# Hand-written order at both ends, first maxima by group, last projection in two parts, causal mask of the maxima on VectorE

## The chip, the core and the metric

One core of one Trainium2 chip. Time is device microseconds (us) of one execution, the median of three runs.

## The reference, cut

Adaptive layer norm, causal attention with 16 query heads and one key/value head, then a mixture of 8 experts of which 2 are taken, on x of shape (2, 1024, 128) in float32.

```python
h = _layernorm(x) * (1 + ca) + sa          # sa..gb: rows of silu(c) @ wmod; |ga|, |gb| at least 0.25
q, (k, v) = h @ Wq, split(h @ Wkv)         # 16 heads of 64; one k and v for all
q, k = rope(q) * 64 ** -0.5, rope(k)
sim = where(causal, -max, q @ k.T)
attn = softmax(sim - max(sim))
x = x + ga * ((attn @ v) @ Wo)
h = _layernorm(x) * (1 + cb) + sb
comb = top-2 softmax weights of h @ gate_w.T
x = x + gb * sum(comb[e] * (h @ expert_w[e].T + expert_b[e]) for e in range(8))
```

## The kernel before

The rows are cut into 8 tiles of 128 for each of 2 batches, which makes 16 parts; each part has two groups of 8 heads (32 groups), and a group goes through one key block of 128 after another ("unit": shift and scores on TensorE, exponential on ScalarE, running sum on GpSimd), then multiplies with v ("pv"). Ahead of a part's units, TensorE computes its scores once more in another layout ("max"), and VectorE reduces them to the row maxima that the units subtract. The causal mask of these maxima is added in PSUM by small bf16 matmuls of TensorE. All engines follow one list of stages, `ORDER`, each taking its own share of it in that order. Four PSUM buffers of two banks are handed out in turn, so a stage waits for the reader of the stage four places ahead. In the last groups the second tile's experts, the last pv and the last projection are interleaved by hand.

Of the kernel before, what the change touches and what calls it, by code (L numbers as in the profile page):

```python
# [7 lines left out]
HEADS, DH = 16, 64  # L8
# [86 lines left out]
def rank(stage):  # L95


    name = stage[0]
    return {"sums": 0, "rT": 1, "wo": 1, "kv": 2, "stats1": 3, "stats2": 3, "norm1T": 4, "norm2T": 4, "router": 4, "combT": 4,
            "top": 5, "bias": 5, "expert": 6, "mix": 6, "q": 8, "mod": 8, "rope": 8, "max": 9}[name]  # L100


def program_order():

    order = [("silu",), ("stats1", 0), ("mod", 0), ("stats1", 1), ("norm1", 0), ("norm1T", 0), ("tab", 0), ("kv", 0),
             ("q0", 0), ("q0", 1), ("cast0", 0), ("norm1", 1), ("q0", 2), ("q0", 3), ("cast0", 1)]
    order += [("max", 0, m) for m in range(len(max_jobs(0)))]
    order += [("norm1T", 1), ("tab", 1), ("mT", 0), ("cast", 1)]
# [9 lines left out]
    for p in range(PARTS - 1):  # L118
# [4 lines left out]
    for p in range(1, PARTS):  # L123
        jobs = [("max", p, m) for m in range(len(max_jobs(p)))]
        where = [2 * p - 2] if p <= 2 else [2 * p - 3, 2 * p - 2]
        for n, G in enumerate(where):
            mine = jobs[len(jobs) * n // len(where):len(jobs) * (n + 1) // len(where)]
            most = len(key_blocks(G)) if G >= 4 else len(mine)
            during[G] += mine[:most]
            before[G] += mine[most:]  # L130
        at(after, 2 * p - 2, "mT", p)
    at(before, 0, "kv", 1)
    at(before, 0, "q", 1, 0)
    at(after, 0, "rope", 1, 0)
    at(before, 1, "q", 1, 1)
    at(before, 1, "mod", 1)
    at(after, 1, "rope", 1, 1)
    at(after, 1, "gates")
    at(after, 1, "cast", 2)
    at(after, 2, "cast", 3)  # L140
    at(after, 1, "scale_wo")
    at(after, 2, "scale_we")
    for t in range(2, TILES):
        at(before, 4 * t - 10 if t > 2 else 0, "stats1", t)
        if t > 2:
            at(between, 4 * t - 9, "norm1", t)
            at(before, 4 * t - 9, "norm1T", t)
        else:
            at(after, 0, "norm1", t)
            at(after, 0, "norm1T", t)  # L150
        at(after, 4 * t - 8, "tab", t)
        at(before, 4 * t - 7, "kv", t)
        at(before, 4 * t - 6, "q", t, 0)
        at(before, 4 * t - 6, "rope", t, 0)
        at(after, 4 * t - 5, "cast", 2 * t)
        at(before, 4 * t - 4, "q", t, 1)
        at(before, 4 * t - 4, "rope", t, 1)
        at(after, 4 * t - 3, "cast", 2 * t + 1)
# [26 lines left out]
    for G in range(GROUPS):  # L185
        n, jobs, small = len(key_blocks(G)), during[G], between[G]
        gaps = max(n - 1, 1)
        for i in range(n):
# [10 lines left out]
    order += [("top", 7, k) for k in range(2)] + [("mix", 6, 1, 0, 4)]  # L199
    order += [("top", 7, k) for k in range(2, TOPS)] + [("mix", 6, 1, 4, EXPERTS)]  # L200
    order += [("norm2T", 8), ("combT", 7), ("router", 8), ("bias", 7), ("expert", 7, 0), ("expert", 7, 1)]
    order += [("top", 8, k) for k in range(4)]
    for k in range(4):
        order += [("mix", 7, 0, 2 * k, 2 * k + 2), ("top", 8, 4 + k)]
    return order + [("combT", 8), ("bias", 8), ("mix", 7, 1, 0, EXPERTS)]


# [13 lines left out]
def ledger():  # L221


    at, turn = {}, 0
    signals, frees, last = [0] * BUFFERS, [0] * BUFFERS, [None] * BUFFERS
    for stage in ORDER:
        if stage[0] in FILLS:
            at[stage] = (turn, signals[turn], frees[turn], last[turn])
            signals[turn] += FILLS[stage[0]]
            frees[turn] += stage[0] != "unit"  # L230
            last[turn] = stage
            turn = (turn + 1) % BUFFERS
    return at
# [16 lines left out]
def build(nc, x, wq, wkv, wo, gate, expert_w, expert_b, c_t, wmod,  # L250
# [5 lines left out]
    with ctx:  # L256
# [19 lines left out]
        half_f = sb("half_f", [T, 2, 2, T])  # L276
        ident_half = sb("ident_half", [T, 2, T], bf16)
        mask_half = sb("mask_half", [T, 2, T], bf16)
# [67 lines left out]
        loaded = {n: sem(f"loaded_{n}") for n in ("x0", "x1", "c", "mod0", "mod1", "back", "ident", "halves", "wkv", "wq0", "wq1", "wo", "we", "late")}  # L346
        rows_loaded = [sem("rows_loaded0"), sem("rows_loaded1")]
        wq_turned = sem("wq_turned")
# [3 lines left out]
        masks_ready = sem("masks_ready")  # L352
# [45 lines left out]
        def _(sp):  # L398
# [21 lines left out]
            for n, src in enumerate((ident, mask)):  # L420
                for e in range(2):
                    sp.dma_start(half_f[e * DH:(e + 1) * DH, n], src.rearrange("(h r) k -> r h k", r=DH))\
                        .then_inc(loaded["halves"], 16)
# [32 lines left out]
        def _(pe):  # L456
# [9 lines left out]
            def unit(G, i):  # L466
                p, g, kb, u = G // 2, G % 2, key_blocks(G)[i], FIRST_UNIT[G] + i
                j, b = divmod(p, 2)
                if i == 0:
                    wait_taken(pe, ("mT", p))  # L470
# [42 lines left out]
            def scores_for_max(p, m):  # L513
# [7 lines left out]
                if m == 0:  # L521
                    pe.wait_ge(k_cast, j + 1)
                    if p == 0:
                        pe.wait_ge(masks_ready, 1)
                to, filled = take(("max", p, m))
                width = c1 - c0
                last_chunk = c1 == (j + 1) * T
                for n, i in enumerate(range(i0, i1)):
                    for e in range(2):
# [3 lines left out]
                                                start=True, stop=not last_chunk)  # L533
                    if last_chunk:

                        for half in range(2):
                            for e in range(2):
                                rows = slice(e * DH, (e + 1) * DH)
                                at = e * BANK + (n + 1) * width
                                last = nc.tensor.matmul(to[:, at - T + half * DH:at], ident_half[rows, half, :],  # L540
                                                        mask_half[rows, half, half * DH:T], start=False, stop=(half == 1))
                last.then_inc(filled, 1)

            def stage_(stage):
# [49 lines left out]
                elif name == "q0":  # L594

                    i = stage[1]
                    if i % 2 == 0:
                        pe.wait_ge(loaded[f"wq{i // 2}"], 16)
                    if i == 0:
                        pe.wait_ge(loaded["back"], 32)  # L600
# [20 lines left out]
                elif name == "mT":  # L621
                    p = stage[1]
                    if len(max_jobs(p)) > PAIRS:
                        pe.wait_ge(max_ready, p - 7)
                    else:
                        wait_taken(pe, ("max", p, len(max_jobs(p)) - 1))
# [37 lines left out]
                elif name == "wo":  # L664
                    p = stage[1]
                    b = p % 2
                    if p == 0:
                        pe.wait_ge(wo_scaled, 1)
                    to, filled = take(stage)
                    for n in range(PAIRS):  # L670
                        if p < PARTS - 1 and n == 0:
                            wait_taken(pe, ("rT", p, 0, 2))
                        elif p == PARTS - 1 and n % 4 == 0:
                            wait_taken(pe, ("rT", p, n // 4, n // 4 + 1))
                        pair = 4 * (n // 4) + 2 * (n % 2) + n // 2 % 2
                        last = nc.tensor.matmul(to[:, 0:DIM], oT[:, p % 2, n, :], wo_g[:, b, pair, :],  # L676
                                                start=(n == 0), stop=(n == PAIRS - 1))
                    last.then_inc(filled, 1)
# [27 lines left out]
                elif name == "bias":  # L706
# [3 lines left out]
                    if n == 0:  # L710
                        pe.wait_ge(we_scaled, 1)
# [26 lines left out]
        def _(act):  # L738
# [13 lines left out]
            for h in range(2):  # L752
                act.dma_start(wq_back[:].rearrange("p (n s d) -> p n s d", s=2, d=HALF)[:, :, h, :],
                              wq.rearrange("p (n s d) -> p n s d", s=2, d=HALF)[:, :, 1 - h, :]).then_inc(loaded["back"], 16)
            act.dma_start(wmod_sb[:, 2 * DIM:6 * DIM], wmod[:, 2 * DIM:6 * DIM]).then_inc(loaded["mod1"], 16)

            def exponential(G, i):
# [8 lines left out]
                elif u == RING - 2:  # L766
                    act.wait_ge(wo_scaled, 1)
                elif u == RING - 1:
                    act.wait_ge(we_scaled, 1)
# [90 lines left out]
            for stage in ORDER:  # L860
# [4 lines left out]
                if stage == ("kv", 0):  # L865
                    act.wait_ge(loaded["halves"], 64)
                    nc.scalar.copy(ident_half[:], half_f[:, 0])
                    nc.scalar.activation(mask_half[:], half_f[:, 1], ACT.Copy, scale=-1.0).then_inc(masks_ready, 1)
                elif stage == ("tab", 1):
# [13 lines left out]
        def _(dve):  # L883
# [7 lines left out]
            def maximum(p, m):  # L891
# [6 lines left out]
                    .rearrange("p e (n c) -> p e n c", c=width)  # L898
                if len(max_jobs(p)) > PAIRS:
# [18 lines left out]
            def stage_(stage):  # L918
# [13 lines left out]
                elif name == "mod":  # L932
# [4 lines left out]
                    else:  # L937
# [11 lines left out]
                            .then_inc(gates_ready, 1)  # L949
                elif name == "kv":  # L950
# [9 lines left out]
                elif name == "q0":  # L960
                    i = stage[1]
                    if i >= 2:
# [23 lines left out]
                elif name == "mT":  # L986
                    p = stage[1]
# [3 lines left out]
                    nc.vector.tensor_tensor(shift[:, p % 2], from_[:, 0:T].unsqueeze(1).to_broadcast([T, PAIRS, T]),  # L991
                                            pick[:].unsqueeze(2).to_broadcast([T, PAIRS, T]), ALU.mult)\
# [20 lines left out]
                elif name == "wo":  # L1013
# [276 lines left out]
```

## Time and profile before

| | us |
|---|---|
| median of 3 runs (lowest to highest) | 576.13 (575.24 to 579.45) |
| the profiled execution: its own time / span of its trace | 575.91 / 574.2 |
| busy in the span: TensorE, VectorE, ScalarE, GpSimd | 534.2, 363.5, 225.6, 366.0 |

Busy us in stretches of the span (TensorE, VectorE, GpSimd) and the clock granted to TensorE, as a share of full speed:

| stretch | TensorE | VectorE | GpSimd | clock |
|---|---|---|---|---|
| 10 to 15 | 2.80 | 0.00 | 0.00 | 1.00 |
| 15 to 25 | 10.00 | 5.33 | 4.47 | 1.00 |
| 25 to 30 | 2.71 | 2.34 | 1.34 | 0.79 |
| 30 to 35 | 3.64 | 1.69 | 0.00 | 0.50 |
| 35 to 40 | 5.00 | 2.45 | 1.10 | 0.50 |
| 40 to 45 | 4.47 | 2.02 | 2.04 | 0.85 |
| 45 to 50 | 2.30 | 2.99 | 1.93 | 0.84 |
| 60 to 70 | 8.55 | 8.31 | 8.99 | 1.00 |
| 70 to 80 | 5.98 | 4.94 | 8.71 | 0.95 |
| 540 to 550 | 10.00 | 7.30 | 1.64 | 1.00 |
| 555 to 560 | 3.69 | 2.85 | 1.19 | 1.00 |
| 560 to 565 | 3.27 | 3.90 | 0.45 | 0.88 |
| 565 to 570 | 3.59 | 2.82 | 0.45 | 0.78 |

A stretch of 10 us in which TensorE is busy 10.00 is filled; where all engines are short of it, they wait for each other or for a transfer. The first unit's matmuls begin at 32.33 us.

### The profile page before, as it was taken

What the parts mean: (1) busy time and instruction counts of PE and PEld (TensorE: products, weight loads), DVE (VectorE), ACT (ScalarE), POOL (GpSimd) and SP (SyncE); (2) the same over time, 40 slices, a digit from 0 to 9 for tenths busy, and PEclk for the clock granted to TensorE, in tenths of its full rate; (3) what the DMA queues carried; (4) which work ended last, traced back from release to release, by engine and by line L of the source; (5) the groups of instructions that cost most, each with busy time, mean ns of one, the idle gap of its engine ahead of it and who ended that gap; (6) DMA issues with size and microseconds to landing.
All of it is one profiled execution on the core that took longest, in us unless ns stands there. A gap on an engine that the chain in (4) does not pass through costs nothing.

```text
span 574.2 us, 12353 instructions
## 1 busy us (share of the span) xinstructions
PE 534.2 (93%) x5092; PEld 402.1 (70%) x5092; DVE 363.5 (63%) x645; ACT 225.6 (39%) x331; POOL 366.0 (64%) x266
## 2 busy tenths in 40 slices
PE   2897879999999999999999999999999999989984
PEld 1775657777677777787778867877776777776752
DVE  1444836867877877676768668756856764618535
ACT  2243342452434344543245424451542462471410
POOL 2413756556657676667877679678886976864610
PEclk9958989999999999999999999999999999999997
DMA  9601211112010201010010100100100000000000
GB/s 175 162 18 43 51 38 45 22 30 56 6 42 1 56 7 42 2 38 6 6 38 2 38 5 3 42 1 6 33 6 7 1 1 2 2 6 6 2 5 14
DMA packets 30518, 15.31 MB, mean 27 GB/s; under 512 B 20472, under 2 KB 26368, under 8 KB 30464
## 3 DMA queue, kind: packets, MB, share of 16 engines
q1 hardware_dynamic: 25088, 13.59, 10.2%
q10 hardware_dynamic: 5376, 0.95, 1.2%
q8 instruction: 40, 0.66, 0.5%
q14 instruction: 14, 0.11, 0.1%
HBM read 6.14 MB, written 1.05 MB: 13 GB/s over the span
## 4 chain that ended last, share of the span: by engine, by line
PE 78%; DVE 7%; POOL 2%; issue 2%; ACT 2%; DMA 0%; POOLq 0%; DVEq 0%; ACTq 0%
PE X L507 21%; PE X L482 20%; PE X L476 7%; PE X L532 6%; PE X L676 5%; PE X L721 4%; PE X L618 4%; PE X L660 3%; PE X L638 2%; PE X L540 2%; DVE max_neg L903 1%; DVE oT L1008 1%; PE X L588 1%; POOL we_g L1191 1%; ACT P L770 1%
## 5 line engine op out<-in xcount | busy, mean ns | idle before, releaser
L1174 POOL TENSOR_TENSOR P_sum<-P_sum,P 128x1024 f32<-128x1024 f32 x74 | 176.3, 2382 | 10.6
L770 ACT ACTIVATE P<-X 128x1024 f32<-128x1024 f32 x144 | 146.8, 1022 | 62.3 <-PE X L482 60.7
L900 DVE TENSOR_REDUCE max_part<-X 128x2 f32<-128x1024 f32 (+3 forms) x108 | 126.7, 1184 | 50.7 <-PE X L540 31.0
L482 PE MATMUL X<-qT,kT 64*128 64x256 f32 x1152 | 151.3, 380 | 0.0
L507 PE MATMUL X<-P,v_sb 128*64 128x256 f32 x1120 | 127.7, 382 | 0.0
L482 PEld LDWEIGHTS X<-qT,kT 64*128 64x128 f32 x1152 | 114.1, 189 | 14.1
L507 PEld LDWEIGHTS X<-P,v_sb 128*64 128x64 f32 x1120 | 77.7, 137 | 42.5 <-issue 4.9
L532 PE MATMUL X<-k_r,q_r 64*128 64x512 f32 (+3 forms) x384 | 92.4, 489 | 2.3 <-ACT q_r L818 2.3
L1164 POOL TENSOR_SCALAR_AFFINE_SELECT P<-P 128x1024 f32<-128x1024 f32 x28 | 30.7, 1096 | 94.9 <-ACT P L770 94.9
L832 ACT COPY o_raw<-X 128x512 f32<-128x512 f32 x32 | 18.8, 586 | 167.6 <-PE X L507 167.6
L476 PE MATMUL X<-shift,ones_r 64*128 64x512 f32 x288 | 70.3, 474 | 4.4 <-DVE shift L991 1.6
L1171 POOL TENSOR_TENSOR P_sum<-P 128x1024 f32<-128x1024 f32 x28 | 66.1, 2362 | 11.9 <-ACT P L770 11.1
L903 DVE TENSOR_REDUCE max_neg<-X 128x2 f32<-128x768 f32 (+3 forms) x44 | 48.7, 1123 | 30.6 <-PE X L540 30.6
L1008 DVE TENSOR_TENSOR oT<-o_raw,X 128x512 f32<-128x512 f32 x32 | 20.6, 684 | 45.4 <-PE X L660 38.6
L532 PEld LDWEIGHTS X<-k_r,q_r 64*128 64x128 f32 x384 | 38.9, 194 | 11.6 <-issue 4.5
L1224 POOL TENSOR_TENSOR q_cos<-q_cos,q_sin 128x1024 f32<-128x1024 f32 x14 | 33.0, 2358 | 15.8 <-DVE q_sin L982 15.7
L476 PEld LDWEIGHTS X<-shift,ones_r 64*128 64x128 f32 x288 | 29.0, 188 | 15.8 <-issue 7.1
L540 PE MATMUL X<-mask_half,ident_half 64*128 64x128 bf16 (+1 forms) x512 | 34.7, 215 | 0.0
L676 PE MATMUL X<-wo_g,oT 128*128 128x128 f32 x256 | 32.8, 281 | 0.7 <-ACT o_raw L832 0.7
L676 PEld LDWEIGHTS X<-wo_g,oT 128*128 128x128 f32 x256 | 29.8, 191 | 4.9 <-ACT P L770 1.7
L721 PE MATMUL X<-we_g,h2T 128*128 128x512 f32 x64 | 32.2, 631 | 0.0
L618 PEld LDWEIGHTS X<-h1T,wq_sb 128*128 128x128 f32 x224 | 26.8, 194 | 2.6 <-issue 2.1
(118 smaller groups left out, 556.0 us busy)
## 6 DMA issues: line engine op xcount, KB each, us to landing
qT<-q_cos SPq DMA_DIRECT2D x112, 64.0 KB, 2.0
rows<-sin_k_dram SPq DMA_DIRECT2D x24, 64.0 KB, 2.3
out_dram<-out_sb SPq DMA_DIRECT2D x16, 64.0 KB, 1.6
x_sb<-x_dram SPq DMA_DIRECT2D x2, 384.0 KB, 7.0
rows<-cos_k_dram SPq DMA_DIRECT2D x8, 64.0 KB, 2.3
P<-wq_dram SPq DMA_DIRECT2D x2, 256.0 KB, 4.1
P<-wq_dram ACTq DMA_DIRECT2D x2, 256.0 KB, 7.2
P<-wo_dram SPq DMA_DIRECT2D x1, 512.0 KB, 8.5
```

The source lines that it names most:

```text
L476: nc.tensor.matmul(to[:, e * BANK:(e + 1) * BANK], ones_r[rows, :], shift[rows, p % 2, 4 * g:4 * g + 4, :].rearrange("p n t -> p (n t)"), ...
L482: last = nc.tensor.matmul(to[:, e * BANK + c * 2 * T:e * BANK + (c + 1) * 2 * T], kT[rows, b, kb * T:(kb + 1) * T], qT[rows, j % 2, b, c, ...
L507: last = nc.tensor.matmul(to[e * DH:(e + 1) * DH, c * 2 * T:(c + 1) * 2 * T], v_sb[:, b, kb, :], source[:, e * BANK + c * 2 * T:e * BANK + ...
L532: last = nc.tensor.matmul(to[:, at:at + width], q_r[rows, p % 2, i // 2 % 2, 2 * (i // 4) + i % 2, :], k_r[rows, b, c0:c1], start=True, st ...
L618: last = nc.tensor.matmul(to[:, at:at + T], wq_sb[:, quad, half].rearrange("p c d -> p (c d)"), h1T[:, t % 2, b, :], start=True, stop=True)
L676: last = nc.tensor.matmul(to[:, 0:DIM], oT[:, p % 2, n, :], wo_g[:, b, pair, :], start=(n == 0), stop=(n == PAIRS - 1))
L721: nc.tensor.matmul(to[:, half * BANK:(half + 1) * BANK], h2T[:, t % 2, b, :], we_g[:, b, 4 * half:4 * half + 4, :].rearrange("p e d -> p ( ...
L770: nc.scalar.activation(P[u % RING][:], X[AT["unit", G, i][0]][:], ACT.Exp, scale=SCALE).then_inc(probs, 1)
L900: nc.vector.tensor_reduce(max_part[:, int(c0 > 0), :, i0:i1], chunks, AX.X, ALU.max)\
L903: nc.vector.tensor_reduce(max_neg[:, p % 2, :, i0:i1], chunks, AX.X, ALU.max, negate=True)\
L1171: nc.gpsimd.tensor_tensor(total, P[(u - 1) % RING][:], P[u % RING][:], ALU.add).then_inc(summed, 1)
L1174: nc.gpsimd.tensor_tensor(total, total, P[u % RING][:], ALU.add).then_inc(summed, 1)
```

## The change

- Causal mask of the maxima: the bf16 mask matmuls and their half-size operands go. VectorE subtracts the mask (128x128, 3e38 above the diagonal) in place in PSUM from the last key chunk of each job, waits for that, and then reduces as before. 88 such subtractions cover the 16 parts: 8 of 1024 elements a partition, 16 of 512, 64 of 256.
- The start (groups 0 to 3) follows a list of its own. The half-swapped copy of Wq, so far two strided loads issued by ScalarE, is made by four copies of VectorE from the Wq already loaded; the load of wmod's second part moves from ScalarE's queue to SyncE's. The first part's maxima are transposed and spread for each group by itself, so that group 0's units need only its own.
- The scaling of the output and expert weights by the gates, one stage each on GpSimd, is split by batch, and the experts' is moved from group 2 to groups 4 and 5.
- The end: the last tile's batch 0 has its router and top-2 ahead of the last part of pv; the last projection is done in two halves, the first ahead of batch 0's transposition of the router weights, and the order of what follows is rewritten. Fourteen stages of the end get a fixed PSUM buffer (`HOMES`) where the others go on in turn.

```diff
+def early_order():
+    order = [("silu",), ("stats1", 0), ("mod", 0), ("stats1", 1), ("back",), ("norm1", 0), ("norm1T", 0), ("tab", 0),
+             ("q0", 0), ("norm1", 1), ("q0", 1), ("kv", 0), ("cast0", 0), ("q0", 2), ("max", 0, 0), ("norm1T", 1),
+             ("tab", 1), ("turn",), ("mT", 0, 0, 1), ("q0", 3), ("unit", 0, 0), ("cast0", 1), ("kv", 1), ("q", 1, 0),
+             ("rope", 1, 0), ("max", 0, 1), ("cast", 1), ("mT", 0, 1, 2), ("max", 1, 0), ("max", 1, 1), ("unit", 1, 0),
+             ("pv", 0), ("q", 1, 1), ("mT", 1, 0, 2), ("mod", 1), ("unit", 2, 0), ("pv", 1), ("unit", 3, 0), ("stats1", 2),
...
-    order += [("norm2", 7), ("sums", 15, 1, 2), ("pv_more", 31, 1), ("norm2T", 7), ("pv_more", 31, 2),
-              ("rT", 15, 1, 2), ("pv_more", 31, 3), ("take", 15), ("wo", 15), ("stats2", 8), ("router", 7), ("expert", 6, 1),
-              ("norm2", 8)]
...
+    order += [("norm2", 7), ("sums", 15, 1, 2), ("pv_more", 31, 1), ("norm2T", 7), ("rT", 15, 1, 2), ("pv_more", 31, 2),
+              ("router", 7)]
+    order += [("top", 7, k) for k in range(TOPS)]
+    order += [("pv_more", 31, 3), ("wo", 15), ("combT", 7), ("take", 15), ("wo_more", 15), ("stats2", 8), ("bias", 7),
+              ("expert", 6, 1), ("mix", 6, 1, 0, EXPERTS), ("norm2", 8), ("expert", 7, 0), ("norm2T", 8),
+              ("mix", 7, 0, 0, 4), ("router", 8), ("expert", 7, 1)]
+    order += [("top", 8, k) for k in range(4)]
...
-                    if last_chunk:
-
-                        for half in range(2):
-                            for e in range(2):
-                                rows = slice(e * DH, (e + 1) * DH)
-                                at = e * BANK + (n + 1) * width
-                                last = nc.tensor.matmul(to[:, at - T + half * DH:at], ident_half[rows, half, :],
-                                                        mask_half[rows, half, half * DH:T], start=False, stop=(half == 1))
...
-            for h in range(2):
-                act.dma_start(wq_back[:].rearrange("p (n s d) -> p n s d", s=2, d=HALF)[:, :, h, :],
-                              wq.rearrange("p (n s d) -> p n s d", s=2, d=HALF)[:, :, 1 - h, :]).then_inc(loaded["back"], 16)
-            act.dma_start(wmod_sb[:, 2 * DIM:6 * DIM], wmod[:, 2 * DIM:6 * DIM]).then_inc(loaded["mod1"], 16)
...
+                if c1 == (j + 1) * T:
+                    if (p, m) == (0, 0):
+                        dve.wait_ge(loaded["mask"], 16)
+                    later = chunks[:, :, :, width - T:width]
+                    link(nc.vector.tensor_tensor(later, later, mask_sb[:].unsqueeze(1).unsqueeze(1).to_broadcast([T, 2, n, T]),
+                                                 ALU.subtract))
...
+                elif name == "back":
+
+                    for h in range(2):
+                        dve.wait_ge(loaded[f"wq{h}"], 16)
+                        own, back = (w[:, h * BANK:(h + 1) * BANK].rearrange("p (n s d) -> p n s d", s=2, d=HALF)
+                                     for w in (wq_raw, wq_back))
+                        for half in range(2):
+                            last = nc.vector.tensor_copy(back[:, :, half, :], own[:, :, 1 - half, :])
+                        last.then_inc(wq_backward, 1)
```

## Rows read from the trace of the kernel before

**Rows 1.** The page's chain by line, then its costliest groups (mean of one, idle before).

```profile
PE X L507 21%; PE X L482 20%; PE X L476 7%; PE X L532 6%; PE X L676 5%; PE X L721 4%; PE X L618 4%; PE X L660 3%; PE X L638 2%; PE X L540 2%; DVE max_neg L903 1%; DVE oT L1008 1%; PE X L588 1%; POOL we_g L1191 1%; ACT P L770 1%
...
L1008 DVE TENSOR_TENSOR oT<-o_raw,X 128x512 f32<-128x512 f32 x32 | 20.6, 684 | 45.4 <-PE X L660 38.6
...
L540 PE MATMUL X<-mask_half,ident_half 64*128 64x128 bf16 (+1 forms) x512 | 34.7, 215 | 0.0
```

**Rows 2.** The timeline of the first 75 us: start, length, engine, line.

```profile
8.28 2.90 ACTq L755 DMA_DIRECT2D wmod_sb<-wmod_dram  x1
...
11.22 0.88 ACT L774 ACTIVATE normed<-x_sb,minus_mean,rstd 128x128 f32<-128x128 f32 x2 [7.92 <-issue]
```

**Rows 3.** The chain of waits of the last 20 us: start, length, engine, line.

```profile
554.37 2.07 PE X L676 x16
...
559.25 0.29 ACT e_sorted L856 x2
...
560.75 0.04 DVE comb L1066
```

More of the change, by code:

```diff
@@ L98, in rank @@
     name = stage[0]
-    return {"sums": 0, "rT": 1, "wo": 1, "kv": 2, "stats1": 3, "stats2": 3, "norm1T": 4, "norm2T": 4, "router": 4, "combT": 4,
+    return {"sums": 0, "mT": 0, "rT": 1, "wo": 1, "kv": 2, "stats1": 3, "stats2": 3, "norm1T": 4, "norm2T": 4, "router": 4, "combT": 4,
             "top": 5, "bias": 5, "expert": 6, "mix": 6, "q": 8, "mod": 8, "rope": 8, "max": 9}[name]
+def early_order():
[4 more added lines that the diff above has]
+             ("pv", 0), ("q", 1, 1), ("mT", 1, 0, 2), ("mod", 1), ("unit", 2, 0), ("pv", 1), ("unit", 3, 0), ("stats1", 2),
+             ("norm1", 2), ("gates",), ("rope", 1, 1), ("pv", 2), ("sums", 0, 0, 2), ("norm1T", 2), ("tab", 2), ("cast", 2),
+             ("scale_wo", 0), ("pv", 3), ("rT", 0, 0, 2), ("kv", 2)]
+    order += [("max", 2, m) for m in range(len(max_jobs(2)))]
+    return order + [("mT", 2, 0, 2), ("cast", 3), ("scale_wo", 1), ("wo", 0)]
 def program_order():
[L105 to L108, printed above, removed]
+    order = early_order()
     during = {G: [] for G in range(GROUPS)}
@@ L115, in at @@
         where[G].append(stage)
-    for p in range(PARTS - 1):
+    for p in range(1, PARTS - 1):
         at(before, 2 * p + 2, "sums", p, 0, 2)
@@ L121, in program_order @@
         at(before, 2 * p + 3, "wo", p)
-    for p in range(1, PARTS):
+    for p in range(3, PARTS):
         jobs = [("max", p, m) for m in range(len(max_jobs(p)))]
-        where = [2 * p - 2] if p <= 2 else [2 * p - 3, 2 * p - 2]
+        where = [4] if p == 3 else [6, 7] if p == 4 else [2 * p - 3, 2 * p - 2]
         for n, G in enumerate(where):
             mine = jobs[len(jobs) * n // len(where):len(jobs) * (n + 1) // len(where)]
-            most = len(key_blocks(G)) if G >= 4 else len(mine)
+            most = len(key_blocks(G))
@@ L129, in program_order @@
             during[G] += mine[:most]
             before[G] += mine[most:]
[L131 to L142, printed above, removed]
+        at(after, where[-1], "mT", p, 0, 2)
+    at(after, 4, "scale_we", 0)
@@ L143, in program_order @@
+    at(after, 5, "scale_we", 1)
     for t in range(2, TILES):
-        at(before, 4 * t - 10 if t > 2 else 0, "stats1", t)
         if t > 2:
[L146 to L155, printed above, removed]
@@ L156, in program_order @@
-        at(before, 4 * t - 4, "q", t, 1)
-        at(before, 4 * t - 4, "rope", t, 1)
-        at(after, 4 * t - 3, "cast", 2 * t + 1)
+            at(before, max(4 * t - 10, 4), "stats1", t)
+            if t > 3:
+                at(between, 4 * t - 9, "norm1", t)
+                at(before, 4 * t - 9, "norm1T", t)
+            else:
+                at(after, 4, "norm1", t)
+                at(after, 4, "norm1T", t)
+            at(after, 4 * t - 8, "tab", t)
+            at(before, 4 * t - 7, "kv", t)
@@ L159, in program_order @@
+        G0, G1 = max(4 * t - 6, 4), max(4 * t - 4, 5)
+        at(before, G0, "q", t, 0)
+        at(before, G0, "rope", t, 0)
+        at(after, max(4 * t - 5, 5), "cast", 2 * t)
+        at(before, G1, "q", t, 1)
+        at(before, G1, "rope", t, 1)
+        at(after, max(4 * t - 3, 6), "cast", 2 * t + 1)
     for t in range(TILES - 1):
@@ L184, in program_order @@
     at(after, 30, "sums", 15, 0, 1)
-    for G in range(GROUPS):
+    for G in range(4, GROUPS):
         n, jobs, small = len(key_blocks(G)), during[G], between[G]
@@ L227, in ledger @@
         if stage[0] in FILLS:
[L228 to L232, printed above, removed]
+            x = turn
+            if stage in HOMES:
+                x = (at["pv", GROUPS - 1][0] + HOMES[stage]) % BUFFERS
+            else:
+                turn = (turn + 1) % BUFFERS
+            at[stage] = (x, signals[x], frees[x], last[x])
+            signals[x] += FILLS[stage[0]]
+            frees[x] += stage[0] != "unit"
+            last[x] = stage
     return at
@@ L344, in build @@
         X = [ctx.enter_context(nc.psum_tensor(f"X{i}", [T, N], f32)) for i in range(BUFFERS)]
-        loaded = {n: sem(f"loaded_{n}") for n in ("x0", "x1", "c", "mod0", "mod1", "back", "ident", "halves", "wkv", "wq0", "wq1", "wo", "we", "late")}
+        loaded = {n: sem(f"loaded_{n}") for n in ("x0", "x1", "c", "mod0", "mod1", "ident", "mask", "wkv", "wq0", "wq1", "wo", "we", "late")}
         rows_loaded = [sem("rows_loaded0"), sem("rows_loaded1")]
-        wq_turned = sem("wq_turned")
+        wq_turned, wq_backward = sem("wq_turned"), sem("wq_backward")
         pick_ready, q_first = sem("pick_ready"), sem("q_first")
@@ L419, in _ @@
             table_rows(1)
-            for n, src in enumerate((ident, mask)):
-                for e in range(2):
-                    sp.dma_start(half_f[e * DH:(e + 1) * DH, n], src.rearrange("(h r) k -> r h k", r=DH))\
-                        .then_inc(loaded["halves"], 16)
+            sp.dma_start(mask_sb[:], mask).then_inc(loaded["mask"], 16)
+            sp.dma_start(wmod_sb[:, 2 * DIM:6 * DIM], wmod[:, 2 * DIM:6 * DIM]).then_inc(loaded["mod1"], 16)
             for b in range(B):
@@ L532, in scores_for_max @@
                         last = nc.tensor.matmul(to[:, at:at + width], q_r[rows, p % 2, i // 2 % 2, 2 * (i // 4) + i % 2, :], k_r[rows, b, c0:c1],
-                                                start=True, stop=not last_chunk)
-                    if last_chunk:
-                        for half in range(2):
-                            for e in range(2):
-                                rows = slice(e * DH, (e + 1) * DH)
-                                at = e * BANK + (n + 1) * width
-                                last = nc.tensor.matmul(to[:, at - T + half * DH:at], ident_half[rows, half, :],
-                                                        mask_half[rows, half, half * DH:T], start=False, stop=(half == 1))
+                                                start=True, stop=True)
                 last.then_inc(filled, 1)
@@ L596, in stage_ @@
                     i = stage[1]
+                    if i == 0:
+                        wait_taken(pe, ("norm1T", 0))
                     if i % 2 == 0:
                         pe.wait_ge(loaded[f"wq{i // 2}"], 16)
-                    if i == 0:
-                        pe.wait_ge(loaded["back"], 32)
+                        pe.wait_ge(wq_backward, i // 2 + 1)
                     to, filled = take(stage)
@@ L663, in stage_ @@
                     last.then_inc(filled, 1)
-                elif name == "wo":
+                elif name in ("wo", "wo_more"):
                     p = stage[1]
                     b = p % 2
[L667 to L671, printed above, removed]
-                            wait_taken(pe, ("rT", p, 0, 2))
[L673 to L678, printed above, removed]
+                    if p < 2:
+                        pe.wait_ge(wo_scaled, p + 1)
+                    last_part = p == PARTS - 1
+                    to, filled = take(stage) if name == "wo" else (X[AT["wo", p][0]], full[AT["wo", p][0]])
+                    halves = range(2) if not last_part else range(1) if name == "wo" else range(1, 2)
+                    for g in halves:
+                        if last_part:
+                            wait_taken(pe, ("rT", p, g, g + 1))
+                        elif g == 0:
+                            wait_taken(pe, ("rT", p, 0, 2))
+                        for n in range(4 * g, 4 * g + 4):
+                            pair = 4 * g + 2 * (n % 2) + n // 2 % 2
+                            last = nc.tensor.matmul(to[:, 0:DIM], oT[:, p % 2, n, :], wo_g[:, b, pair, :],
+                                                    start=(n == 0), stop=(n == PAIRS - 1))
+                    if halves[-1] == 1:
+                        last.then_inc(filled, 1)
                 elif name == "norm2T":
@@ L864, in _ @@
                     stage_(stage)
[L865 to L869, printed above, removed]
+                if stage == ("turn",):
                     for h in range(2):
@@ L961, in stage_ @@
                     i = stage[1]
+                    if i == 0:
+                        wait_taken(dve, ("tab", 0))
                     if i >= 2:
@@ L1012, in stage_ @@
                     last.then_inc(free_of(stage), 1)
-                elif name == "wo":
+                elif name == "wo" and stage[1] < PARTS - 1 or name == "wo_more":
                     p = stage[1]
                     t, b = divmod(p, 2)
+                    stage = ("wo", p)
                     from_ = wait_full(dve, stage)
@@ L1178, in stage_ @@
                 if name == "scale_wo":
+                    b = stage[1]
                     wait_taken(pool, ("gates",))
                     pool.wait_ge(loaded["wo"], 16)
-                    for b in range(B):
-                        last = nc.gpsimd.tensor_tensor(wo_g[:, b], wo_raw[:].rearrange("p (n d) -> p n d", d=DIM),
-                                                       gates[:, 0, b, :].unsqueeze(1).to_broadcast([T, PAIRS, DIM]), ALU.mult)
-                    last.then_inc(wo_scaled, 1)
+                    nc.gpsimd.tensor_tensor(wo_g[:, b], wo_raw[:].rearrange("p (n d) -> p n d", d=DIM),
+                                            gates[:, 0, b, :].unsqueeze(1).to_broadcast([T, PAIRS, DIM]), ALU.mult)\
+                        .then_inc(wo_scaled, 1)
                 elif name == "scale_we":
@@ L1187, in stage_ @@
                     pool.wait_ge(loaded["late"], 32)
-                    nc.gpsimd.tensor_tensor(eb_g[:], eb_sb[:].unsqueeze(1).to_broadcast([EXPERTS, B, DIM]),
-                                            gates[0:EXPERTS, 1], ALU.mult)
-                    for b in range(B):
-                        last = nc.gpsimd.tensor_tensor(we_g[:, b], we_raw[:].rearrange("p (n d) -> p n d", d=DIM),
-                                                       gates[:, 1, b, :].unsqueeze(1).to_broadcast([T, EXPERTS, DIM]), ALU.mult)
-                    last.then_inc(we_scaled, 1)
+                    b = stage[1]
+                    if b == 0:
+                        nc.gpsimd.tensor_tensor(eb_g[:], eb_sb[:].unsqueeze(1).to_broadcast([EXPERTS, B, DIM]),
+                                                gates[0:EXPERTS, 1], ALU.mult)
+                    nc.gpsimd.tensor_tensor(we_g[:, b], we_raw[:].rearrange("p (n d) -> p n d", d=DIM),
+                                            gates[:, 1, b, :].unsqueeze(1).to_broadcast([T, EXPERTS, DIM]), ALU.mult)\
+                        .then_inc(we_scaled, 1)
                 elif name in ("stats1", "stats2"):
```

35 lines of the change are left out of this document (15 added, 20 removed).

## The prediction

> From about 80 us on TensorE is almost filled, so the kernel is bound there by its instructions; at the two ends it stands idle and waits for the other engines.
>
> In the middle the change takes the mask matmuls off TensorE. Their busy time is 34.7 us, but they overlap the matmuls beside them, and the chain holds only 2% of the span for them, about 11.5 us [rows 1]. VectorE gets 16 times 2048 elements to subtract; at 684 ns for 512 elements [rows 1] that is 44 us, a little more with the fixed cost of the many small ones. VectorE was busy 363.5 of 574.2 us, so on average it has the room, but every masked buffer is now held 0.4 to 1.3 us longer, in a ring of four. I take 5 us of the 11.5 as lost to that: 6 us gained.
>
> At the start ScalarE issues transfers until 11.2 us and normalises only then, after 7.92 us without work [rows 2]. Without those loads the first normalisation can begin some 4 us earlier, and the first unit no longer waits for both groups' maxima; with fewer gaps between 25 and 50 us the clock, which was at its lower level (1.2 GHz) from 30 to 40 us, should stay up for part of that. I take 9 us for the start.
>
> At the end half of the 2.07 us of the last projection and the top-2 step of batch 0, 1.5 us from 559.25 to 560.79, leave the path behind the last pv [rows 3]; say 3 us.
>
> Sum: 576.1 - 6 - 9 - 3 = 558 us. The strongest way to a slower time is that VectorE, in order and already at 8.31 of 10 us between 60 and 70, becomes what the maxima wait for: then TensorE waits out most of the 44 us, and with the ends' gain the kernel takes about 590 us.
>
> I predict 558 us, with a range of 547 to 571; chances 0.80 for faster by over 1%, 0.12 for within 1%, 0.08 for slower by over 1%.

## The result and the profile after

The change made the kernel slower by 1.0%: 583.26 us median of four runs (581.55 to 583.67), beside 577.26 us (575.24 to 579.45) for the kernel before; ratio 1.0098, 95% interval 1.0051 to 1.0144. The profiled execution took 583.67 us, its span 581.8 us (before: 575.91 and 574.2).

The page of the kernel after, busy time by engine, then the chain, then the costliest groups; these lines answer to [rows 1]:

```profile
PE 521.2 (90%) x4581; PEld 391.1 (67%) x4581; DVE 408.3 (70%) x738; ACT 224.6 (39%) x329; POOL 366.1 (63%) x266
...
PE 64%; DVE 25%; issue 5%; ACT 2%; POOL 2%; DMA 0%; SPq 0%; DVEq 0%; POOLq 0%; ACTq 0%
PE X L516 19%; PE X L491 15%; PE X L485 5%; PE X L679 5%; DVE X L898 5%; DVE max_neg L904 5%; PE X L538 5%; DVE max_part L901 5%; PE X L725 4%; PE X L617 3%; PE X L660 2%; DVE oT L1021 2%; PE X L606 1%; DVE q_cos L987 1%; DVE q_sin L994 1%
...
L898 DVE TENSOR_TENSOR X<-X,mask_sb 128x256 f32<-128x256 f32 (+2 forms) x88 | 48.0, 546 | 33.6 <-PE X L538 33.4
```

The mask matmuls, 2% of the chain before, are gone. In their place the subtraction (L898) has 5% of the chain, and the reductions behind it, of which the page before lists 1% (L903), have 10% (L904 and L901). VectorE's share of the chain went from 7% to 25%, though its busy time rose only from 363.5 to 408.3 us.

Where the time went is read best from ScalarE's first exponential of a group, because every kernel here computes the same groups in the same sequence. A group is 8 heads of a part, a part is 128 rows of one batch; part 2 begins with group 4, part 4 with group 8. The table gives these times from the timelines of the two kernels (us from the span's start):

| first exponential of | before | after | after minus before |
|---|---|---|---|
| group 0 | 34.89 | 26.80 | -8.09 |
| group 3 | 71.61 | 52.71 | -18.90 |
| group 4 | 82.94 | 76.77 | -6.17 |
| group 7 | 113.47 | 114.72 | +1.25 |
| group 8 | 121.87 | 130.73 | +8.86 |
| group 29 | 485.50 | 495.93 | +10.43 |
| end of the span | 574.2 | 581.8 | +7.6 |

The new start reaches group 3 almost 19 us earlier and then loses 28 us up to group 8. The long middle changes the balance by 1.6 us, the end wins 2.8 us back.

The first of these losses, in VectorE's timeline of the kernel after:

```profile
62.81 0.28 DVE L968 COPY v_sb<-X 128x128 f32<-128x128 f32 x1
63.01 0.69 DVE L898 TENSOR_TENSOR X<-X,mask_sb 128x512 f32<-128x512 f32 x1
63.73 1.23 DVE L904 TENSOR_REDUCE max_neg<-X 128x4 f32<-128x1024 f32 x1
64.87 0.69 DVE L898 TENSOR_TENSOR X<-X,mask_sb 128x512 f32<-128x512 f32 x1
65.60 1.22 DVE L904 TENSOR_REDUCE max_neg<-X 128x4 f32<-128x1024 f32 x1
66.74 0.69 DVE L898 TENSOR_TENSOR X<-X,mask_sb 128x512 f32<-128x512 f32 x1
67.46 1.23 DVE L904 TENSOR_REDUCE max_neg<-X 128x4 f32<-128x1024 f32 x1
68.60 0.69 DVE L898 TENSOR_TENSOR X<-X,mask_sb 128x512 f32<-128x512 f32 x1
69.33 1.22 DVE L904 TENSOR_REDUCE max_neg<-X 128x4 f32<-128x1024 f32 x1
```

And TensorE's timeline beside it (in brackets the idle time before, and what ended it):

```profile
62.09 1.55 PE L538 MATMUL X<-k_r,q_r 64*128 64x256 f32 x16
70.61 0.48 PE L628 MATMUL X<-ident_sb,max_neg 128*128 128x128 f32 x1 [6.96 <-DVE max_neg L904]
70.87 3.62 PE L679 MATMUL X<-wo_g,oT 128*128 128x128 f32 x16
```

TensorE writes the scores of all four jobs of part 2 in 1.55 us and then stands for 6.96 us, until VectorE has subtracted and reduced four times. The clock granted to TensorE falls in the pause, to 0.76 on the mean from 60 to 72 us; the 16 matmuls of L679 behind it take 3.62 us, against 2.07 us for 16 of the same kind at the end of the kernel before [rows 3].

The second loss lies ahead of group 8. From 109.5 to 128.1 us almost every piece of the chain is VectorE's: the subtractions and reductions of part 4's eight jobs, then the spreading of its maxima (L1004). The stretch from 108 to 128 us (length, busy us and instructions of TensorE, its weight loads, VectorE, ScalarE and GpSimd, then TensorE's granted clock, the DMA share and GB/s), and the wait of TensorE at its end:

```profile
108.00:128.00 20.00, 14.53 (x124) 10.43 (x122) 17.90 (x27) 6.69 (x10) 8.75 (x8) 0.99 0.16 38
128.18 0.79 PE L485 MATMUL X<-shift,ones_r 64*128 64x512 f32 x2 [2.92 <-DVE shift L1004]
```

The diff changes more of the order than groups 0 to 3: part 3's maxima move from groups 3 and 4 to group 4 alone, and part 4's from groups 5 and 6 to groups 6 and 7, right ahead of the group that needs them.

### The profile page after: what moved, and what is told of

Same layout as the page of the kernel before. It is cut to its first block, busy times and chain, and to the rows that moved or that the text cites. A ratio compares the mean times of both kernels' runs of the same rounds, so it can differ in the third digit from the quotient of the medians.

```text
span 581.8 us, 11422 instructions
## 1 busy us (share of the span) xinstructions
PE 521.2 (90%) x4581; PEld 391.1 (67%) x4581; DVE 408.3 (70%) x738; ACT 224.6 (39%) x329; POOL 366.1 (63%) x266
## 3 DMA queue, kind: packets, MB, share of 16 engines
HBM read 5.42 MB, written 1.05 MB: 11 GB/s over the span
## 4 chain that ended last, share of the span: by engine, by line
PE 64%; DVE 25%; issue 5%; ACT 2%; POOL 2%; DMA 0%; SPq 0%; DVEq 0%; POOLq 0%; ACTq 0%
PE X L516 19%; PE X L491 15%; PE X L485 5%; PE X L679 5%; DVE X L898 5%; DVE max_neg L904 5%; PE X L538 5%; DVE max_part L901 5%; PE X L725 4%; PE X L617 3%; PE X L660 2%; DVE oT L1021 2%; PE X L606 1%; DVE q_cos L987 1%; DVE q_sin L994 1%
## 5 line engine op out<-in xcount | busy, mean ns | idle before, releaser
L1188 POOL TENSOR_TENSOR P_sum<-P_sum,P 128x1024 f32<-128x1024 f32 x74 | 176.4, 2383 | 11.1 <-ACT P L769 0.6
L491 PE MATMUL X<-qT,kT 64*128 64x256 f32 x1152 | 154.7, 387 | 0.0
L901 DVE TENSOR_REDUCE max_part<-X 128x2 f32<-128x1024 f32 (+3 forms) x108 | 127.0, 1185 | 21.1 <-PE X L538 17.0
L491 PEld LDWEIGHTS X<-qT,kT 64*128 64x128 f32 x1152 | 116.6, 193 | 15.4
L538 PE MATMUL X<-k_r,q_r 64*128 64x512 f32 (+3 forms) x384 | 82.5, 470 | 1.8 <-ACT q_r L817 1.3
L485 PE MATMUL X<-shift,ones_r 64*128 64x512 f32 x288 | 68.4, 461 | 9.2 <-ACT P L769 4.0
L1185 POOL TENSOR_TENSOR P_sum<-P 128x1024 f32<-128x1024 f32 x28 | 66.2, 2363 | 11.7 <-ACT P L769 10.0
L898 DVE TENSOR_TENSOR X<-X,mask_sb 128x256 f32<-128x256 f32 (+2 forms) x88 | 48.0, 546 | 33.6 <-PE X L538 33.4
L904 DVE TENSOR_REDUCE max_neg<-X 128x2 f32<-128x768 f32 (+3 forms) x44 | 49.7, 1129 | 1.5
L538 PEld LDWEIGHTS X<-k_r,q_r 64*128 64x128 f32 x384 | 34.9, 193 | 14.7 <-issue 3.8
L679 PEld LDWEIGHTS X<-wo_g,oT 128*128 128x128 f32 x256 | 31.5, 200 | 7.3 <-issue 3.2
L679 PE MATMUL X<-wo_g,oT 128*128 128x128 f32 x256 | 34.7, 291 | 1.8 <-DVE oT L1021 1.0
L725 PE MATMUL X<-we_g,h2T 128*128 128x512 f32 x64 | 30.7, 605 | 0.0
```

Of the source, the lines that this page charges most:

```text
L485: nc.tensor.matmul(to[:, e * BANK:(e + 1) * BANK], ones_r[rows, :], shift[rows, p % 2, 4 * g:4 * g + 4, :].rearrange("p n t -> p (n t)"), ...
L491: last = nc.tensor.matmul(to[:, e * BANK + c * 2 * T:e * BANK + (c + 1) * 2 * T], kT[rows, b, kb * T:(kb + 1) * T], qT[rows, j % 2, b, c, ...
L538: last = nc.tensor.matmul(to[:, at:at + width], q_r[rows, p % 2, i // 2 % 2, 2 * (i // 4) + i % 2, :], k_r[rows, b, c0:c1], start=True, st ...
L725: nc.tensor.matmul(to[:, half * BANK:(half + 1) * BANK], h2T[:, t % 2, b, :], we_g[:, b, 4 * half:4 * half + 4, :].rearrange("p e d -> p ( ...
L898: link(nc.vector.tensor_tensor(later, later, mask_sb[:].unsqueeze(1).unsqueeze(1).to_broadcast([T, 2, n, T]), ALU.subtract))
L901: nc.vector.tensor_reduce(max_part[:, int(c0 > 0), :, i0:i1], chunks, AX.X, ALU.max)\
```

## The experiments

A job is the part of a part's scores that fills one PSUM buffer; "TensorE's mask" are the bf16 matmuls of before, "VectorE's mask" the subtraction. Each ratio is to the kernel before, on the same chip.

**The order with TensorE's mask.** The mask's part of the change is undone, the rest stays:

```diff
-                    link(nc.vector.tensor_tensor(later, later, mask_sb[:].unsqueeze(1).unsqueeze(1).to_broadcast([T, 2, n, T]),
-                                                 ALU.subtract))
...
+                        for half in range(2):
+                            for e in range(2):
...
+                                last = nc.tensor.matmul(to[:, at - T + half * DH:at], ident_half[rows, half, :],
+                                                        mask_half[rows, half, half * DH:T], start=False, stop=(half == 1))
```

> The kernel after with one part undone: the mask of the maxima is again added by TensorE's bf16 matmuls, every order of the change stays. Theory 1 (VectorE's subtractions eat the gain: between the exponentials of groups 4 and 8 the kernel after loses 15 us of lead, with 44 to 48 us more work on VectorE): the new order alone is faster than the kernel before, 555 to 568 us. Theory 2 (the hand-written order only puts off work that groups 4 to 8 must then do, the mask's place matters little): 578 to 586 us.

Measured: 570.0 us, ratio 0.9854 (0.9789 to 0.9918).

**The mask alone on VectorE**, in the order of before (the same lines, the other way round, in the kernel before):

```diff
-                                last = nc.tensor.matmul(to[:, at - T + half * DH:at], ident_half[rows, half, :],
-                                                        mask_half[rows, half, half * DH:T], start=False, stop=(half == 1))
...
+                    link(nc.vector.tensor_tensor(later, later, mask_sb[:].unsqueeze(1).unsqueeze(1).to_broadcast([T, 2, n, T]),
+                                                 ALU.subtract))
```

> The kernel before with only the mask moved to VectorE, the order of before. Theory 1: slower than before by 10 to 25 us, 587 to 602 us. Theory 2: within 1% of before or faster by up to the 11.5 us that the chain held for the mask matmuls, 565 to 580 us.

Measured: 578.5 us, ratio 1.0034 (1.0 to 1.0067).

**The order without a mask of the maxima**, and **the kernel before without one** (both sides of the diff above left out):

> The kernel after without any mask of the maxima, neither on VectorE nor on TensorE: the maxima then run over the later keys of the diagonal block too, which leaves out the masking of the maxima (the exponentials are still masked). It is the floor of what the place of the mask can give with this order. Theory 1: 545 to 560 us, some 10 us below the same order with TensorE's mask. Theory 2: no lower than 570 us.

> The kernel before without any mask of the maxima (left out as in the run beside it). It prices the mask matmuls in the old order. If the chain's 2% is their price: 576 - 11.5 = 565 us. If they are hidden beside the matmuls around them: 573 to 577 us. If their whole busy time of 34.7 us counts: 542 us.

Measured: 555.6 us, ratio 0.9608 (0.9542 to 0.9675); and 562.9 us, ratio 0.9737 (0.9674 to 0.9801).

The four runs and the two kernels of the change make a table of median us (beside all of them the kernel before took 577.3):

| | TensorE's mask | VectorE's mask | no mask |
|---|---|---|---|
| order of before | 577.3 | 578.5 | 562.9 |
| new order | 570.0 | 583.3 | 555.6 |

Neither theory holds as it stood. Theory 1 is right that the order with TensorE's mask is faster (by 2 us less than its range) and that VectorE's mask eats the gain, but missed the price in the old order (10 to 25 us expected over before, 1.2 measured). Theory 2 had the mask alone on VectorE in its range (565 to 580 us), but is wrong that the mask's place matters little in the new order (578 to 586 us expected, 570.0 measured); its other half, that the new start puts work off, comes back below. TensorE's mask costs 14.4 us in either order (577.3 - 562.9, 570.0 - 555.6). VectorE's costs 15.6 us in the old order and 27.7 in the new one: as much as what it replaces in one, 13 us more in the other.

The traces say where. The table gives what VectorE's mask adds to the time of an exponential, against the same order without a mask (the last row is of two runs told below). One start was seen to vary by some 2 us at group 8 between kernels that share it (119.95 and 117.85 us).

| | up to group 4 | up to group 8 | from group 8 to 29 |
|---|---|---|---|
| order of before | 3.8 | 5.1 | 11.1 |
| new order | 7.4 | 16.3 | 11.2 |
| new order with both repairs | 3.6 | 6.4 | 11.1 |

**Where the 13 us arise.** TensorE's mask for tiles 0 to 2, VectorE's for tiles 3 to 7, new order (the first pair of lines against the run with TensorE's mask, the second against the kernel after):

```diff
-                last_chunk = c1 == (j + 1) * T
+                last_chunk = c1 == (j + 1) * T and (j <= 2)
...
-                if c1 == (j + 1) * T:
+                if c1 == (j + 1) * T and not (j <= 2):
```

> The order of the change with the mask on TensorE for the maxima of tiles 0 to 2 (parts 0 to 5) and on VectorE for tiles 3 to 7. With TensorE's mask everywhere this order took 570.0 us, with VectorE's everywhere 583.3. If the 13 us arise where the maxima of the first tiles run as bursts in front of their groups: 569 to 573 us. If each of the 16 parts loses its share (0.8 us a part): 577 to 580 us.

Measured: 570.3 us, ratio 0.9916 (0.9899 to 0.9933); beside this run and the three that follow the kernel before took 574.9 us. Group 8 comes at 118.80 us in place of 130.73. By these times nearly all of the 13 us lies in the first three tiles; by the ratios (0.9916, beside 0.9854 and 1.0098) it is three quarters. In the traces 11.9 of the 13.0 us between this kernel and the kernel after are gone by group 8.

**The burst of part 2**, VectorE's mask everywhere, one change in the hand-written list, which also moves a cast and a rope forward:

```diff
-             ("pv", 0), ("q", 1, 1), ("mT", 1, 0, 2), ("mod", 1), ("unit", 2, 0), ("pv", 1), ("unit", 3, 0), ("stats1", 2),
-             ("norm1", 2), ("gates",), ("rope", 1, 1), ("pv", 2), ("sums", 0, 0, 2), ("norm1T", 2), ("tab", 2), ("cast", 2),
-             ("scale_wo", 0), ("pv", 3), ("rT", 0, 0, 2), ("kv", 2)]
-    order += [("max", 2, m) for m in range(len(max_jobs(2)))]
+             ("pv", 0), ("q", 1, 1), ("mT", 1, 0, 2), ("mod", 1), ("unit", 2, 0), ("cast", 2), ("rope", 1, 1), ("pv", 1), ("max", 2, 0), ("unit", 3, 0),
+             ("stats1", 2), ("norm1", 2), ("max", 2, 1), ("gates",), ("pv", 2), ("max", 2, 2), ("sums", 0, 0, 2),
+             ("norm1T", 2), ("tab", 2), ("max", 2, 3), ("scale_wo", 0), ("pv", 3), ("rT", 0, 0, 2), ("kv", 2)]
```

> The kernel after, VectorE's mask everywhere, with one change of order: the four maxima jobs of part 2, which run one behind the other just ahead of group 4 (62 to 71 us), are put one by one between the stages of groups 1 to 3, where VectorE was idle (0.00 of 5 us from 50 to 55, 0.96 from 55 to 60); the rope of tile 1's second batch comes a few stages earlier for it. If the burst is what costs: group 4 comes 4 to 7 us earlier and the kernel ends at 576 to 580 us. If only VectorE's total work counts: 582 to 585 us.

Measured: 571.5 us, ratio 0.9933 (0.9917 to 0.995), beside 1.0098 of the kernel after, with the same subtractions and reductions on VectorE. Group 4 comes at 66.66 us in place of 76.77, group 8 at 119.40 in place of 130.73. That is more than was expected, and the clock shares in it. The 12 us from 60 in the kernel after (columns as above):

```profile
60.00:72.00 12.00, 4.96 (x45) 4.26 (x42) 10.38 (x13) 2.39 (x4) 4.11 (x3) 0.76 0.30 64
```

The same of the kernel with part 2's maxima spread:

```profile
60.00:72.00 12.00, 11.94 (x133) 10.11 (x131) 10.14 (x16) 3.99 (x5) 6.84 (x5) 1.00 0.12 23
```

VectorE is as busy in both (10.38 and 10.14 of 12 us); TensorE is busy 4.96 us in one and 11.94 in the other, at 0.76 and at 1.00 of its clock. Up to group 8 the mean clock is 0.88 in the kernel after and 0.93 with the spread; how much of the gain is the clock's was not separated.

The burst costs something without VectorE's mask too. In the new order without any mask TensorE stands there for 4.02 us in place of 6.96, until the four reductions are done:

```profile
64.56 0.47 PE L626 MATMUL X<-ident_sb,max_neg 128*128 128x128 f32 x1 [4.02 <-DVE max_neg L896]
```

There group 4 comes 7.5 us earlier in the run with both repairs (61.92 in place of 69.38), and group 8 4.5 us earlier; with VectorE's mask the spread alone gave 10.1 and 11.3.

**The start against the end.** New start, TensorE's mask, the end in the order of before:

```diff
-HOMES = {("sums", 15, 1, 2): 1, ("norm2T", 7): 3, ("rT", 15, 1, 2): 2, ("router", 7): 1, ("wo", 15): 3, ("combT", 7): 1,
...
+HOMES = {}
...
+              ("rT", 15, 1, 2), ("pv_more", 31, 3), ("take", 15), ("wo", 15), ("wo_more", 15), ("stats2", 8), ("router", 7),
+              ("expert", 6, 1), ("norm2", 8)]
```

> The order of the change with TensorE's mask, but the end in the order of before (no fixed buffers, the last projection's halves one right behind the other). If the 7.3 us of the order with TensorE's mask come mostly from the end, as the 1.8 us of lead between groups 8 and 28 say: 574 to 577 us. If they come from the start: 570 to 571 us.

Measured: 574.7 us, ratio 0.9989 (0.9968 to 1.0011), as expected if the gain comes from the end. In its trace group 29 comes at 481.58 us, 3.9 earlier than before, but the old end then takes 90.2 us in place of 88.7. As a whole, even with TensorE's mask, the new start without the new end gains nothing that can be measured.

What had been done by the first exponential of group 3, in the kernel before and in the new order with TensorE's mask (columns as above):

```profile
0.00:71.61 71.61, 50.24 (x408) 41.60 (x409) 33.21 (x60) 21.91 (x40) 28.20 (x46) 0.88 0.44 90
0.00:54.06 54.06, 39.24 (x260) 30.67 (x260) 23.62 (x49) 16.05 (x29) 16.19 (x33) 0.85 0.39 95
```

The new order is 17.6 us earlier there, but has run 148 matmuls fewer and 12 us less of GpSimd's work.

**The experts' scaling early**, TensorE's mask:

```diff
-    at(after, 4, "scale_we", 0)
-    at(after, 5, "scale_we", 1)
...
-    return order + [("mT", 2, 0, 2), ("cast", 3), ("scale_wo", 1), ("wo", 0)]
+    return order + [("mT", 2, 0, 2), ("cast", 3), ("scale_wo", 1), ("scale_we", 0), ("scale_we", 1), ("wo", 0)]
```

> The order of the change with TensorE's mask, with the experts' scaling on GpSimd put ahead of group 4 in place of behind groups 4 and 5. In the chain of that kernel the second unit of group 6 waits for it (2.4 us of scaling, exponential at 100.1 us). If the wait is real: 566 to 569 us. If something else holds the group back as well: 570 us.

Measured: 568.6 us, ratio 0.9877 (0.9856 to 0.9899), which overlaps with the ratio without it. Group 8 comes at 117.32 us, but at 117.85 in the run above, which has the same start without this edit. By itself it is not shown to gain anything.

**Both repairs** (the spread of part 2's maxima and the early scaling) with four kinds of mask, the last two edits put together; in the shared one the conditions read `j <= 2 or m % 2 == 0`:

> The order of the change with TensorE's mask and both repairs of the start: part 2's maxima spread between groups 1 to 3, the experts' scaling ahead of group 4. If the burst of part 2's maxima (4.5 us on the chain of that order with TensorE's mask) is a loss there too: group 8 at 113 to 116 us and 562 to 566 us in all. If the lead is lost again ahead of group 8 to the next burst, that of part 4: 567 to 569 us.

> The same order with both repairs and no mask of the maxima at all (the masking of the maxima is left out; the exponentials are masked). Without a repair 555.6 us. If the repairs count without a mask as well: 550 to 554 us; else 555 to 556 us.

> Both repairs; the mask on TensorE for tiles 0 to 2, and for tiles 3 to 7 on TensorE for every even job and on VectorE for every odd one. From group 8 to 28 either engine alone costs some 9 us over no mask. If VectorE's cost there is a matter of its queue being full at times, half the subtractions cost well under half of it, and this ends 2 to 4 us below the run with TensorE's mask everywhere. If each subtraction costs the same: no difference.

> The kernel after, VectorE's mask everywhere, with both repairs. With the spread alone 571.5 us. The wait for the experts' scaling is on its chain too (2.4 us at 93.5 us): 568 to 570 us if group 8 follows from it; 571 to 572 us if the burst of part 4's maxima (99 to 117 us, VectorE without a pause) sets group 8 by itself.

Measured on one chip:

| mask of the maxima | us | ratio to before |
|---|---|---|
| TensorE | 565.5 | 0.9817 (0.9764 to 0.987) |
| none | 551.6 | 0.9569 (0.9506 to 0.9633) |
| shared by jobs in tiles 3 to 7 | 562.4 | 0.9776 (0.9722 to 0.983) |
| VectorE | 571.0 | 0.9907 (0.988 to 0.9934) |

With TensorE's mask and with none group 8 comes 6.5 and 4.5 us earlier than without the repairs (113.50 and 109.96 us), and the times are 4.5 and 4.0 us lower; the intervals of the ratios overlap with those without them, so it is the traces that show the gain. With VectorE's mask the time is that of the spread alone (0.9907 beside 0.9933, the intervals overlap). Group 8 comes at 116.40 us: the next burst, that of part 4's eight jobs, is on the chain. No run puts these jobs back into groups 5 and 6. The stretch from 98 to 113.5 us of that kernel (columns as above):

```profile
98.00:113.50 15.50, 10.96 (x94) 7.90 (x91) 14.89 (x26) 6.78 (x10) 5.82 (x3) 1.00 0.17 41
```

And how its chain goes on from there (start, length, engine and line):

```profile
112.48 0.96 DVE max_neg L901
113.44 1.14 DVE shift L1001
114.58 0.04 issue
114.62 0.50 PE X L482 x2
115.12 1.23 PE X L488 x8
```

VectorE is busy 14.89 of 15.5 us; behind the last reduction of part 4 it spreads the maxima, and only then can TensorE begin with group 8's shift and scores.

The shared mask came 3.1 us below TensorE's mask with the same order, as expected if VectorE's price comes from a full queue. It is the fastest kernel here that still masks the maxima, and beats both kernels of the change. The one without a mask is faster still; a row's maximum then runs over its later keys in the diagonal tile too, so the exponentials are shifted by another number than the reference's. A softmax does not change with the shift as long as nothing underflows, but that depends on the inputs.

**The middle.** One stretch of 332 to 340 us, from a little before or behind the first exponential of group 8, in four kernels (columns as above, TensorE first, VectorE third). The kernel before:

```profile
120.00:460.00 340.00, 337.85 (x3326) 254.89 (x3324) 238.57 (x401) 142.51 (x200) 247.59 (x155) 1.00 0.08 19
```

The kernel after:

```profile
130.00:470.00 340.00, 330.55 (x3018) 249.70 (x3016) 264.15 (x456) 140.99 (x198) 248.48 (x155) 0.99 0.08 19
```

The kernel before without a mask of the maxima:

```profile
118.00:450.00 332.00, 328.74 (x3030) 249.12 (x3028) 237.90 (x400) 141.45 (x201) 249.26 (x155) 1.00 0.08 19
```

The kernel with the mask shared by jobs:

```profile
113.00:450.00 337.00, 333.51 (x3180) 252.45 (x3180) 250.54 (x426) 141.13 (x199) 249.41 (x155) 1.00 0.08 19
```

The idle time of TensorE is the stretch less its busy time: 2.15 us before, 9.45 us after, 3.26 us without a mask, 3.49 us with the shared one. These stretches do not hold quite the same work. The table counts the same from group 8's first exponential to group 29's:

| | us | TensorE busy | TensorE idle |
|---|---|---|---|
| before | 363.6 | 361.5 | 2.2 |
| after | 365.2 | 353.5 | 11.7 |
| before, no mask | 353.8 | 350.2 | 3.6 |
| shared by jobs | 360.9 | 356.7 | 4.2 |

The matmuls of the mask are 11.3 us of real work there. VectorE's full mask saves 8.0 of them and gives TensorE 9.5 us more to wait. With half the subtractions on VectorE, TensorE saves 4.8 us and waits only 2.0 us more.

## Why the prediction was wrong

It forecast 558 us, 18 us faster, as a sum of 6 us for the mask in the middle, 9 us for the start and 3 us for the end. The kernel came 1.0% slower. The main cause: the new start sets maxima one behind the other in front of the groups that need them, and VectorE, which now subtracts the mask in each, is what TensorE waits for there (a group is 8 heads of a part, a part 128 rows of one batch, a job the scores of a part that fill one PSUM buffer; groups 0 to 7 are the first two tiles). With the mask put back on TensorE and the new order kept, the kernel took 570.0 us in place of 583.3; with TensorE's mask for the first three tiles alone, 570.3; and with VectorE's mask everywhere, but the four jobs of one burst spread over the stages before it, 571.5 (0.9933 of before, where the change is at 1.0098). Between the forecast of 18 us less and the 6.0 us more that were measured lie 24.0 us. The mask has 19.3 of them: 6 us gained were forecast, and it lost 13.3 (583.3 - 570.0). The two ends have 4.7: 12 us were forecast, and with the mask left on TensorE the new order gained 7.3 (577.3 - 570.0).

- **The mask, 11.5 us off TensorE: right in kind, a little low.** Without any mask the kernel before takes 562.9 us in place of 577.3, so TensorE's mask costs 14.4 us. The 11.5 us were the 2% that these matmuls had of the profile's chain of waits, a good measure; their 34.7 us of busy time were not, since they overlap their neighbours.
- **VectorE's new work, 44 us: right in size.** The 88 subtractions took 48.0 us. 512 elements took 0.69 us and 1024 took 1.23, which is 1.05 ns an element and some 0.15 us for each instruction. The Trainium skill, page "VectorE: DVE Perf Modes", sections "Specifications" and "Why PSUM operands drop a tier", gives a clock of 0.96 GHz and says that float32 operands in PSUM are held to the 1× mode, one result a cycle; the estimate from these is 1.04 ns an element, and this trace agrees with 1.05.
- **The price of that work, 5 us: the step that failed.** It was read from VectorE's mean: 363.5 busy of 574.2 us, so there is room. With the mask alone moved and the order of before, it cost 578.5 - 562.9 = 15.6 us, about as much as TensorE's matmuls; with the new order 583.3 - 555.6 = 27.7 us. In the traces some 11 us of either lie between groups 8 and 29; the rest, 5.1 us in the old order and 16.3 in the new one, lies ahead of group 8. In the new order part 2's four jobs follow each other on VectorE from 63.0 to 70.6 us while TensorE is idle for 6.96 us. Across the first 131 us VectorE is busy 80.29 us and still decides the time twice over, because in those stretches (17.90 of the 20 us from 108 to 128) it has hardly any room. The four jobs in a row cost something by themselves: without any mask TensorE is idle for 4.02 us there.
- **The middle, 6 us gained: nothing gained.** From group 8's first exponential to group 29's the kernel takes 363.6 us before and 365.2 after, against 353.8 and 354.0 without a mask in either order. In the kernel after, TensorE is busy 8.0 us less there than before and waits 9.5 us more. With part 2's jobs spread and the scaling of the experts' weights put earlier, that stretch takes 354.0 us without a mask, 363.8 with TensorE's, 365.1 with VectorE's, and 360.9 where every second job goes to VectorE. If half of TensorE's mask costs half of its 9.8 us, 2.0 us are left for VectorE's half, where all of it costs 11.1. So the cost is not by the instruction; that it comes when VectorE's room is used up fits this, but was not shown apart. That PSUM buffers held longer are the way in which TensorE is made to wait there was argued from the four buffers that are handed out in turn; no run separates it from results of VectorE that come late for other reasons.
- **The start, 9 us: the second step that failed. Its mechanism was right, the gain was not.** ScalarE's first normalisation did move from 11.22 to 6.89 us once it issued fewer loads, and the first exponential from 34.89 to 26.80. But the lead was work put off. By the first exponential of group 3 the kernel before had run 408 matmuls and 28.20 us of GpSimd's work; the new order with TensorE's mask had run 260 and 16.19. By group 8 both had done the same (891 and 888 matmuls), at 121.87 and 119.95 us. With the new start, TensorE's mask and the old end the whole kernel takes 0.9989 (0.9968 to 1.0011) of before. A point on the list of stages measures progress only if everything before it in the old list has been done.
- **The clock: right where it was forecast, and it fell elsewhere.** The prediction wanted fewer gaps between 25 and 50 us, and there the mean granted clock did rise from 0.69 to 0.84. But the gaps moved: from 60 to 72 us the granted clock is 0.76 of 2.4 GHz in the kernel after, so part of it at 1.2 GHz, and 1.00 before; 16 matmuls that took 2.07 us at full clock took 3.62 behind the pause. The Trainium skill, page "TensorE: Matmul & The Clock Gate", section "Loop structure matters more than you think", warns that a long wait for a DMA between matmuls makes TensorE go cold; here the wait was for VectorE, and the trace agrees.
- **The end, 3 us: right.** From group 29's first exponential to the end of the span it is 88.7 us before and 85.9 after; in nine further kernels with the new end it lies between 85.8 and 86.2. The same start with the old end has 90.2.
- **The strongest way to be slower was the right one**, VectorE becoming what the maxima wait for, but it was priced for the whole kernel at 590 us. It holds in bursts ahead of group 8, and with the new order it cost 13 us more than the mask on TensorE.

With the rest of the new order kept, part 2's maxima spread, the experts' scaling earlier and the mask shared between the two engines in tiles 3 to 7, the kernel took 562.4 us, 0.9776 (0.9722 to 0.983) of before.

## What to carry to other kernels

An engine's mean idle time is no room for new work: look at the stretches where its results are waited for, and ask whether it is full there. The Trainium skill, page "Perfetto Trace Analysis", section "Optimization Strategy" under "Identifying Performance Opportunities", says that the most contended engine can change over a kernel's regimes and that interleaving them can help; here the interleaving of four jobs alone brought the kernel from 1.0098 to 0.9933 of before.

When work moves from a full engine to one with slack, try half of it: in the middle of this kernel half of the subtractions cost some 2 us by the estimate above, and all of them cost more than they saved (11.1 us, for 9.8 on TensorE). And measure a new order at a point where both orders have done the same work, because a start that reaches its first result 8 us earlier may only have put the rest off.

## What the runs showed of the hardware

A dependent reduction starts right behind the subtraction that it waits for: 63.01 us plus 0.69 us of subtraction, and the reduction begins at 63.73. The explicit wait between the two costs 0.03 us, so what the mask costs on VectorE is the subtraction itself. And the next subtraction begins at 64.87, 1.14 us behind the start of a reduction that is shown with 1.23 us: the two overlap by 0.09 us, so sums of shown lengths are a little above what a run of such instructions takes.
